# A graph-attention edge stage on one core: row weights read from PSUM, and local numbers spread and compared a quarter at a time

## What was changed

Three things change, all in the edge stage.

1. **Weights in PSUM.** ACT's `weights` exponentiates the scores twice, first into `weights_ps` in PSUM bank 6, then in place as before. DVE's `step` takes its second input from `weights_ps` instead of from `vg`. The scores in `vg` stay the denominators' columns for PE.
2. **Quarters.** The local numbers use one PSUM bank (5) instead of two. `locals_in` is one product of 1x512 instead of two, `turned_hot` one comparison of 128x512 instead of 128x1024, and each happens four times a chunk instead of twice. Each `locals_in` but a chunk's first waits that DVE has compared the quarter before it, and each of the four parts of `expanded` waits for its own quarter.
3. **Other places.** PE: `locals_in` at the chunk's start and after steps 2, 5 and 8 (was: start and 5); `expanded` after steps 4, 7, 9 and 11 (was: 7, 9, 12 and 14). DVE: `turned_hot` after steps 4, 7, 10 and 13, ahead of that step's piece for the next chunk (was: after 6 and 10, behind it).

The prologue for chunks 0 and 1 changes alike.

```diff
-DUMMY, ACC, PREP, LOCAL = 0, 2, 4, 5
-BETWEEN = (7, 9, 12, 14)
+DUMMY, ACC, PREP, LOCAL, WEIGHTS = 0, 2, 4, 5, 6
+LOCALS_AFTER, TURNED_AT, EXPANDED_AFTER = (2, 5, 8), (4, 7, 10, 13), (4, 7, 9, 11)
...
-        local_all = ps[:, LOCAL * D:(LOCAL + 2) * D]
+        local_part = bank[LOCAL]
+        weights_ps = bank[WEIGHTS][:, 0:P].rearrange("p (s i h) -> p s i h", s=U, i=2)
...
             def weights(c, v):
                 act.wait_ge(s("e_sub"), c + 1)
+                act.activation(weights_ps, score_cols(v), ACT.Exp)
                 act.activation(score_cols(v), score_cols(v), ACT.Exp).then_inc(s("p_exp"), 1)
...
-            def turned_hot(c, h):
-                if h == 0:
+            def turned_hot(c, q):
+                if q == 0:
                     wait_past(dve, s("er_mm"), c, 1)
-                dve.wait_ge(s("lc_mm"), 2 * c + (h + 1))
-                dve.tensor_scalar(hot_t[:, h * 2 * D:(h + 1) * 2 * D], local_all, p_no[:], None, ALU.is_equal).then_inc(s("hot_t"), 1)
+                dve.wait_ge(s("lc_mm"), V * c + (q + 1))
+                dve.tensor_scalar(hot_t[:, q * D:(q + 1) * D], local_part, p_no[:], None, ALU.is_equal).then_inc(s("hot_t"), 1)
...
             def step(i, v):
                 row_ = halves(vg[:, v * U + i, :], HALF)
-                weighed(row_, row_, row_[:, :, D // 2:]).then_inc(s("step_pv"), 1)
+                weighed(row_, row_, weights_ps[:, i]).then_inc(s("step_pv"), 1)
...
+                    if i in TURNED_AT and ahead:
+                        turned_hot(c + 2, TURNED_AT.index(i))
                     if i == 0:
                         summed_parts(c + 1)
...
                     elif i == 6:
                         outer_ends(c + 1)
-                        if ahead:
-                            turned_hot(c + 2, 0)
...
                     elif i == 10:
                         moved(c + 1)
-                        if ahead:
-                            turned_hot(c + 2, 1)
...
             def expanded(c, b, g):
                 if g == 0:
                     wait_past(pe, s("e_lin"), c, 1)
-                if g % 2 == 0:
-                    pe.wait_ge(s("hot_t"), 2 * c + (1 + g // 2))
+                pe.wait_ge(s("hot_t"), V * c + (1 + g))
...
-            def locals_in(c, b, r, h):
-                if h == 0:
+            def locals_in(c, b, r, q):
+                if q == 0:
                     pe.wait_ge(s(f"chunk_in{b}"), 32 * (r + 1))
-                if later(c, 1) or h:
-                    pe.wait_ge(s("hot_t"), 2 * c + h)
-                for i in range(2):
-                    cols = slice((2 * h + i) * D, (2 * h + i + 1) * D)
-                    last = product(local_all[:, i * D:(i + 1) * D], [(ones_b[0:1, :], locals_[:, b, cols])])
-                last.then_inc(s("lc_mm"), 1)
+                if later(c, 1) or q:
+                    pe.wait_ge(s("hot_t"), V * c + q)
+                product(local_part, [(ones_b[0:1, :], locals_[:, b, q * D:(q + 1) * D])]).then_inc(s("lc_mm"), 1)
...
+                    if ahead and i in LOCALS_AFTER:
+                        locals_in(c + 2, k % 2, lap_round(n, k + 2, 2), 1 + LOCALS_AFTER.index(i))
+                    if ahead and i in EXPANDED_AFTER:
+                        expanded(c + 2, k % 2, EXPANDED_AFTER.index(i))
...
-                    elif i == 5 and ahead:
-                        locals_in(c + 2, k % 2, lap_round(n, k + 2, 2), 1)
...
-                    elif i in BETWEEN and ahead:
-                        expanded(c + 2, k % 2, BETWEEN.index(i))
```

More of the change, by code:

```diff
@@ L1308, in _ @@
             dve.memset(halves(ps[:, DUMMY * D:(DUMMY + 2) * D], D)[:, :, 0:HALF], 0.0).then_inc(s("dummy_set"), 1)
-            turned_hot(0, 0)
-            turned_hot(0, 1)
+            for q in range(U // V):
+                turned_hot(0, q)
             summed_parts(0)
@@ L1325, in _ @@
             shifted(0, 0)
-            turned_hot(1, 0)
-            turned_hot(1, 1)
+            for q in range(U // V):
+                turned_hot(1, q)
             chunks(dve, chunk)
@@ L1728, in _ @@
             pe.wait_ge(s("er_split"), 5)
-            for h in range(2):
-                locals_in(0, 0, 0, h)
+            for q in range(U // V):
+                locals_in(0, 0, 0, q)
             for g in range(U // V):
@@ L1736, in _ @@
             turned_max(0)
-            for h in range(2):
-                locals_in(1, 1, 0, h)
+            for q in range(U // V):
+                locals_in(1, 1, 0, q)
             for g in range(U // V):
```

## The computation

```python
e = el[src] + er[dst]                        # 8 heads
e = where(e >= 0, e, NEG_SLOPE * e)
exp_e = exp(e - segment_max(e, dst)[dst])
a = exp_e / max(segment_sum(exp_e, dst)[dst], 1e-16)
rst = segment_sum(feat_v[src] * a[:, :, None], dst)   # 8 heads x 64
```

## The kernel as it stood

| | |
|---|---|
| median of 3 runs | 2937.3 us (2928.68 to 2940.39) |
| the profiled execution: its own time, its span | 2937.26 us, 2935.4 us |
| busy over the span: PE, DVE, ACT, POOL | 78%, 63%, 35%, 48% |
| first and last `summed_parts` (line 1161) | 814.6 and 2060.1 us |
| granted clock of PE, mean of the execution | 0.857 |

### Profiler output for the unedited kernel

One profiled execution on the slowest core, in us unless ns is written; L12 is line 12 of the kernel. 1 busy time (PEld: TensorE's weight loads), 2 busy tenths in 40 slices (PEclk: granted clock), 3 DMA queues, 4 the chain that ended last, 5 costly groups with the idle time before them and its releaser, 6 DMA issues. The chain is left out here.

```text
span 2935.4 us, 49484 instructions
## 1 busy us (share of the span) xinstructions
PE 2298.1 (78%) x11249; PEld 1705.6 (58%) x11250; DVE 1850.4 (63%) x3950; ACT 1031.9 (35%) x2749; POOL 1416.0 (48%) x1406
## 2 busy tenths in 40 slices
PE   4899999866668888888888888888655439999900
PEld 4677777622246656565656656655555438888800
DVE  4444444358878778777776787777567524444455
ACT  0111111100055445545444455444456413333300
POOL 0000000060047888887887788876047552222266
PEclk9899999879989889889888999988855559999955
DMA  3112222275436666667666667665399924444499
GB/s 137 49 64 72 64 71 72 82 259 169 159 93 184 185 173 188 190 181 198 191 190 193 181 195 203 190 186 168 124 306 208 179 59 146 143 145 147 130 338 370
DMA packets 231062, 482.93 MB, mean 165 GB/s; under 512 B 49540, under 2 KB 75652, under 8 KB 230824
## 3 DMA queue, kind: packets, MB, share of 16 engines
q0 software_dynamic: 85936, 274.85, 33.4%
q1 hardware_dynamic: 134752, 196.94, 22.2%
q10 hardware_dynamic: 10136, 8.39, 0.9%
HBM read 367.68 MB, written 112.37 MB: 164 GB/s over the span
## 5 line engine op out<-in xcount | busy, mean ns | idle before, releaser
L654 POOL DMA_INDIRECT arena<-v_table,idx x832 | 991.4, 1192 | 440.7 <-PE ps L1676 221.1
L1676 PE MATMUL ps<-arena 128*128 128x260 f32 x3328 | 961.8, 436 | 16.6 <-DVE ps L1241 16.4
L1676 PEld LDWEIGHTS ps<-arena 128*128 128x128 f32 x3328 | 664.9, 213 | 177.7 <-DVE arena L1244 38.7
L793 ACT ACTIVATE arena<-ps x832 | 501.9, 603 | 308.5 <-issue 187.4
L1244 DVE TENSOR_TENSOR arena<-arena 128x512 f32<-128x512 f32 x832 | 560.0, 674 | 0.0
L1487 PE MATMUL ps<-arena 128*128 128x24 bf16 (+4 forms) x1994 | 398.9, 330 | 93.1 <-DMA arena<-q_table 78.9
L1487 PEld LDWEIGHTS ps<-arena 128*128 128x128 f32 (+1 forms) x1994 | 268.3, 192 | 225.2 <-issue 92.4
L1492 PE MATMUL ps<-ident,arena 128*128 128x128 f32 x1128 | 213.5, 307 | 176.1 <-DVE arena L1357 118.8
L1492 PEld LDWEIGHTS ps<-ident,arena 128*128 128x128 f32 x1128 | 151.5, 160 | 196.5 <-DVE arena L1357 123.0
L630 POOL TENSOR_SCALAR ag<-ag 128x1 f32<-128x1 f32 x49 | 10.7, 219 | 488.3 <-DVE ag L1029 488.3
L694 POOL DMA_INDIRECT arena<-xn_table,e_idx x105 | 99.2, 945 | 281.1 <-PE ps L1492 261.7
(11 more groups left out here) (263 smaller groups left out, 3434.4 us busy)
## 6 DMA issues: line engine op xcount, KB each, us to landing
y_table<-arena SPq DMA_DIRECT2D x105, 256.0 KB, 2.5
arena<-in_x SPq DMA_DIRECT2D x98, 256.0 KB, 2.8
arena<-v_table,idx POOLq DMA_INDIRECT x832
v_table<-arena SPq DMA_DIRECT2D x49, 260.0 KB, 2.9
agg<-arena SPq DMA_DIRECT2D x49, 260.0 KB, 3.4
arena<-agg SPq DMA_DIRECT2D x49, 260.0 KB, 7.4
x_mix<-arena SPq DMA_DIRECT2D x49, 256.0 KB, 2.7
arena<-x_mix SPq DMA_DIRECT2D x49, 256.0 KB, 11.0
```

Source lines behind the costliest of these rows:

```text
L654: pool.indirect_dma_start(vg[:, v * U + i, :], None, v_table, bass.IndirectOffsetOnAxis(ap=idx[:, j, i:i + 1], axis=0))\
L793: act.activation(halves(fin[:, bass.ds(room, DH)], HALF), halves(ps[:, bass.ds(room, 2 * D)], D)[:, :, 0:HALF], ACT.Copy).then_inc(s("act_ ...
L1676: return pe.matmul(sums[h], hot[:, i // V, i % V, :], vg[:, b * U + i, h * HALF:(h + 1) * HALF], start=False, stop=(i == U - 1), skip_grou ...
```

## Timing with the edit

Run time went down by 3.7%.

The changed kernel takes 2828.01 us (median of 4 runs, 2821.08 to 2831.67), the kernel before 2937.23 us beside it (2928.68 to 2940.39): the ratio is 0.963, with an interval from 0.9602 to 0.9658. That is 109 us less, where 120 were forecast (2817, range 2775 to 2875), so the measured time lies in the range and 11 us above the point. The profiled execution after has a span of 2827.9 us, 107.5 less than before.

A forecast was written before the change was run, and what follows sets the result against it. POOL's issues and the DVE-PE loop were both taken to bound the edge stage. The chain saves 140 us, POOL 159; with 20 added for coupling, 120 less: 2937 - 120 = 2817 us, range 2775 to 2875.

The forecast's parts named there:

- Two paces: Edge stage: POOL's issues (1196 of 1210 us) and the DVE-PE loop through `er_mm` (21.73 us a chunk) both pace it.
- POOL's issue: Gather issue, line 654: 1.205 us falls to 1.00 to 1.03; 50 of 200 us waiting stay, POOL 159 us less.
- Rival A: POOL's issue does not get shorter, the second SBUF input not being what held it: 2928 us; chance 0.05.
- The weighting: DVE's `step` with second input in PSUM: no change taken, bounds -5 and +21 ns a step.
- rivals B and D: B: PSUM input slows `step` by 63 ns, 2867 us, chance 0.06. D: single bank makes PE stand, slower, chance 0.04.
- rival D: Single bank for local numbers makes PE stand at four hand-overs; at 0.9 us each, 3001 us; chance 0.04.
- The second exponential: ACT's added exponential into PSUM, 0.2 to 0.31 us: 0.1 us of wait on DVE a chunk.
- Quarters: Four DVE comparisons of 0.692 us for two of 1.279: +0.21 us a chunk on DVE, PE's work unchanged.
- The clean chunk: Chunk without a closing, clock 1.00: PE 19.0, DVE 19.3, with hand-overs 19.5 us against 21.73 before.
- Closings: Closings of sums cost PE 2.0 us each, 48 of them 97 us, unchanged.
- Clock and coupling: Edge stage: slow clock costs a third of 40 us, mean clock 0.94 or more; 20 us added for POOL-chain coupling.
- Rival C: Waits move but slow clock stays, or closings set a growing share: 2844 to 2868 us; chance 0.13.

The follow-up runs named there:

- e8: Kernel before with only the last two parts of `expanded` earlier (PE steps 10 and 11), halves and SBUF weights kept: 2944.32 us, ratio 0.9978 to the kernel before.
- e1: Changed kernel with weights from SBUF again and no second exponential; quarters and new places kept: 2896.37 us, ratio 0.9875 to the kernel before.
- e2: Changed kernel with `expanded` back behind steps 7, 9, 12 and 14, weights still in PSUM: 2940.63 us, ratio 1.0029 to the kernel before.
- e5: Changed kernel plus a third exponential into columns of bank 6 that nobody reads: 2847.84 us, ratio 0.9647 to the kernel before.
- e3: Changed kernel with PE's transposition of the maxima one step later, between step 11's products and its closing: 2855.09 us, ratio 0.9736 to the kernel before.
- e6: Changed kernel with DVE's fourth comparison behind step 14's second scan and the fourth `expanded` part behind PE's step 12: 2845.50 us, ratio 0.9645 to before.

## Review

### Why the prediction was right, and where its terms were off

*Two paces, both to be relieved: right, and shown.* The prediction's last sentence, that either alone holds the stage, is the square above: e8 and e1 run into POOL at 1199 of 1200 and 1159 of 1160 us, e2 into the circle (with the open end on the quarters said there).

*POOL's issue: right; the rest mis-sized to the safe side.* Forecast was 1.00 to 1.03 us, measured 0.979: of the 200 us of waiting inside issues not 50 but (979 - 942) ns x 777 = 29 us stay. Rival A is refuted by this and by e1, where the old input brings 1176 ns back. The Trainium skill (SBUF — State Buffer, "Who interferes with whom") infers that `tensor_tensor` doesn't hold descriptor generation; these runs disagree with it for two inputs in SBUF and 512 columns.

*The weighting and rivals B and D: right.* 669 ns for 674, bounds -5 and +21: it came out at the lower one. Comparisons wait 35.9 us in the stage, 0.7 a chunk, against over 2 us for rival D. The Trainium skill's fixed cost for a PSUM input (VectorE: DVE Perf Modes, the section on the TRN2 errata) would have shown as some 740 ns, an estimate by that page on the 674 of before; the trace does not have it.

*The second exponential: too high, if anything.* 0.1 us a chunk was put; DVE hardly waits for it, and waits 0.17 us a chunk with a third one (e5). The time does not move by as much as the runs could tell.

*Quarters: too low.* The comparison was costed by a PSUM read of the same size that writes float32, 692 ns; this one writes bf16 and takes 744. Four of them for two of 1279 are +0.42 us a chunk, not +0.21.

*The clean chunk: the step that failed.* 19.5 us was forecast, made of PE's 18.52 of work, 0.47 behind the rescaling and 0.5 for the hand-overs; 20.38 was measured, made of 19.02, 0.36 and a stand of 1.00 at the maxima. So of the 0.88 us too little, 0.50 are PE's work and 0.5 the stand beyond what the hand-overs were given, less 0.11 behind the rescaling. PE's work had been put as the same: its products cover 16.8 us of the chunk instead of 16.3, and the four of 1x512, now apart from each other, 1.5 instead of 1.2, the two overlapping; that it is their being interrupted more often is argued and not shown. The stand is the step proper. The prediction took PE's 21.73 us apart into 18.52 of work and the stands at the scores and behind the rescaling, and left out the longest, 1.59 us at the maxima, though it stood in the trace of before; it then noted that PE needs DVE 4 steps ahead there, called the corridor even, and gave it no price of its own. It went from "DVE 19.3, PE 19.0" to 19.5 as though the two only had to share the longer of them; a circle that goes through each once, DVE to line 1223 and then PE's last five steps, is longer than either. That this stand lengthens the clean chunk is shown by e3 and e6 (20.30 and 20.05 us), that the whole time does not hang on it, by their ratios.

*Closings: right at 2.0 us in the mean.* The openings of new sums on PE, 840 to 1930 us, four records a closing:

```profile
L1662 PE MATMUL ps<-zeros 1*128 1x260 bf16 x172 | 34.5, 281 | 50.1 <-ACT arena L795 50.1
```

(34.5 + 50.1) / 43 = 1.97 us, against 2.0 in the earlier trace rows. That their long waits can be shortened by moving one ACT instruction, the prediction did not see.

*Clock and coupling.* The stage clock is 0.96 as asked (0.94 or more). Of 1139.6 us, 51 x 20.38 = 1039 and 48 x 1.97 = 95 leave 6 for the slow clock and all else, where 13 was put. The 20 us for coupling were not needed: with 81 us of waits for PE, POOL is no second pace. So that the sum came out near is in part luck, for its errors are opposite: +45 (51 x 0.88) from the clean chunk, -2 from closings, -7 from the clock and -20 from the coupling are +16; the stage saved 105.9 us where 120 were put, 14 less. Rival C does not hold: the slow clock went.

### What to carry to other kernels

Before an edit that relieves one wait, sum the work of every engine that the next wait could name, its issue time included: an engine whose work and issue time fill the stage, as POOL's 1187 of 1210 us, makes the edit worthless alone, and the edit must be judged with its partner. Where two engines hand over to each other, price the circle that passes through both, piece by piece, not the longer of their sums. An instruction that waits for late data belongs behind the short ones that others wait for: one ACT piece moved by two steps was worth 0.7%, and with it either of two other edits, worth nothing before, brought some 0.5% more, near the limit of what these runs can tell.

### What the runs showed of the hardware that was not expected

- A gather's issue on POOL takes 0.94 us, and longer where DVE is in an instruction with two SBUF inputs. Counted over the stage in both traces, issues that start under the weighting last 1.30 us in the mean before (290 of them) and 0.96 after (400, of which 98% are within 30 ns of the 0.945 of an undisturbed one); where DVE is idle, 0.95 in both; under the one-hot comparison, which keeps two SBUF inputs, 1.44 and 1.13. What is added is for the most part what is left of that DVE instruction, less about 0.13 us, and more where another such one follows.
- The exponential of 128x128 takes 281 ns into PSUM and 309 into SBUF. Line 782, whole run:

```profile
L782 ACT ACTIVATE ps<-arena x52: 281/281/282, 823.4 to 1971.6; 128x128 f32<-128x128 f32 x52
```

- A comparison of 128x512 from PSUM to bf16 takes 744 ns, the nearest one to float32 692. Whether the output type or the operation makes the difference was not tried.
- The granted clock falls to its lower level 47 times in the 1210 us of before and 20 times in the 1090 us after, 276 and 96 us at 1.2 GHz together, while PE's idle time there went from 145 to 93 us (1210.00 - 1064.91 and 1090.00 - 996.53, the rows of the stage). That 52 us less of idle time go with fewer than half the falls was not expected; what of the gain is the clock's and what the stands' own was not told apart by a run.
